# Storing split output weights in DRAM in the first batch row and loading them in the second (Mamba-2 layer, one core)

## The chip, the cores and the metric

One NeuronCore of a Trainium2 chip runs the whole program. The metric is device time in microseconds (us) of one execution. Engines are named as the profile names them: PE (TensorE matmuls), DVE (VectorE), ACT (ScalarE), POOL (GpSimd) and SP (SyncE, which here only issues DMA transfers). L911 is line 911 of the kernel before.

## What is computed

The reference is one Mamba-2 block and one gated feed-forward block, each with a residual and a layer norm, on 2 batch rows of 512 tokens with 512 features. The part that matters here is the end of the Mamba-2 block, the product with the output weights:

```python
yg = y * jax.nn.silu(gate)
yg_g = yg.reshape(Bsz, S, NG, GROUP)               # 8 groups of 1024 channels
rstd = jax.lax.rsqrt(jnp.mean(jnp.square(yg_g), axis=-1, keepdims=True) + EPS)
out = (yg_g * rstd).reshape(Bsz, S, INTER) * norm_w
return out @ out_proj_w.T                          # 8192 channels -> 512 features
```

The scale norm_w belongs to a channel, so the kernel multiplies it into the rows of out_proj_w. Neither of them depends on the batch row.

## The kernel before, in words

**Units and steps.** The work of the Mamba-2 block is cut into U = 16 units: unit u is group u % 8 of batch row u // 8, so units 0 to 7 are the first row and 8 to 15 the second. Each unit has CPB = 4 steps of 128 tokens; step n is u * 4 + q. All engines run a loop over the 64 steps, each with its own hand-written order, and meet through semaphores. While step n of a unit does the scan, the projections of the next unit run between: `jobs_of(n)` (L238) gives five lists j[0] to j[4] of jobs, 18 jobs per unit ("c" for a convolved tile, "g" for a gate tile). In unit 15 the jobs are the start of the feed-forward block instead ("x" transposes normalised rows, "f" is a feed-forward tile).

**Three passes.** fp32 products are done as three fp32r products of split operands: every operand is a high part (rounded) and a low part (the rest). For the weights of the projections ACT rounds (L609), POOL subtracts (L504). A ring of NW = 5 slots holds them: SP loads the piece five jobs on when PE has finished a job (`load_piece`, L299; the issue is L318), and ACT splits it as soon as it has evacuated the job two later (L669).

**Output weights.** Per unit they are 128 x 8 x 512 numbers, 2.1 MB. `load_wo(u)` (L371) loads them raw, in four transfers, into the second half of wo (`wo_raw`), at step q = 0, once PE has done the output product of the unit before (semaphore out_mm). At q = 1, `scale_wo` on ACT (L697, L700) writes wo[:, 0] = rounded(raw * norm_w), eight instructions in two blocks of four; `scale_wo` on DVE (L908, L911) writes wo[:, 1] = raw * norm_w - wo[:, 0] over the raw weights, eight instructions in one block. Semaphores wo_hi and wo_lo count them. Both are done for every unit, though the second row's weights are those of the first.

**Output product.** `project_out(n - 1)` (L1117) runs on PE during step n: eight matmuls high x high (L1124), eight low x high (L1127), eight high x low (L1130), the last eight waiting for wo_lo one by one. It needs y_hi (ACT L679), y_lo (POOL L540); ahead of it `square_sum` (L1134, L1136) needs DVE's sums (L870), which need ACT's squares (L684). `late(n)` (L253) is true at q = 1 of units 0 to 14: there the output product comes after the projection job j[3], at all other steps before it. The dictionary `at` (L268) follows the same order and gives each job one of three PSUM banks in turn.

**Around it.** At the end of a step PE does the transposes of the next x (L1147) and the products with the decayed scores (L1232), which wait for DVE's score products (L865). In DVE's order at q = 1: second exponents (L857), `scale_wo`, mean square (L895), scores (L865), sum of the output (L905). In unit 15 PE transposes the rows of the first layer norm (L1093), ACT copies them (L648), DVE makes the low parts (L795), and L1084 of the feed-forward waits for those. One DMA queue, SP's, carries all transfers in the order of issue in the code.

Of the kernel before, what the change touches and what calls it, by code (L numbers as in the profile page):

```python
# [7 lines left out]
F32 = mybir.dt.float32  # L8
# [5 lines left out]
P = 128  # L14
B, S, DM = 2, 512, 512
TOK = B * S
NCH = TOK // P
CPB = S // P
G, HG, HD = 8, 16, 64
NH = G * HG  # L20
GC = HG * HD
XT = GC // P
# [10 lines left out]
U = B * G  # L33
# [10 lines left out]

def build(nc, hid_t, hid_rows, w_pieces, w_dt, conv_wb, chan, dt_bias, w_out, ffn_gate, ffn_up, ffn_down,
          neg_heads, identity, tri, last_row, out, cs_rows, ecs_rows, stat_rows, sums):
    with ExitStack() as ctx:
        def sb(name, shape, dtype=F32):
            return ctx.enter_context(nc.sbuf_tensor(name, shape, dtype))  # L50
# [12 lines left out]
        def sem(name):  # L63
            return ctx.enter_context(nc.semaphore(name))
# [4 lines left out]
        wo_room, wo = sb_shared(("wo_room", [P, 2, XT, DM], F32), ("wo", [P, 2, XT, DM], F32R))  # L69
        yhl = sb("yhl", [P, 2, XT, P], F32R)  # L70
# [68 lines left out]
        wo_in = [sem(f"wo_in{i}") for i in range(4)]  # L139
        wo_hi = sem("wo_hi")  # L140
        wo_lo = sem("wo_lo")
        gst_in = [sem("gst_in0"), sem("gst_in1")]
        csg_in = sem("csg_in")
        cpar_in = [sem("cpar_in0"), sem("cpar_in1")]
# [48 lines left out]
        out_mm = sem("out_mm")  # L193
# [58 lines left out]

        def late(n):  # L253

            return n % CPB == 1 and n // CPB + 1 < U

        IN_STEPS = 10
        tail = [("f", i, x) for i in range(IN_STEPS, FT) for x in range(2)]
# [13 lines left out]
        def bank(job):  # L272
            return ring[at[job] % NRING]
# [24 lines left out]
        def _(sp):  # L298
# [21 lines left out]
            def load_after(job):  # L320

                if job in piece and piece[job] + NW < len(pieces):
                    load_piece(piece[job] + NW)
# [24 lines left out]
            def load_chan(u):  # L348
                if u >= 2:
                    sp.wait_ge(xd_done, CPB * (u - 1))  # L350
                    sp.wait_ge(wo_lo, XT * (u - 1))
                sp.dma_start(chp[:, u % 2, :, :], chan[u % G]).then_inc(chan_in[u % 2], 16)

            def load_gst(u):
# [14 lines left out]
                sp.dma_start(csg[:, :, :], src[:, S_CS, b * CPB:(b + 1) * CPB, :]).then_inc(csg_in, 16)  # L369

            def load_wo(u):  # L371
                if u:
                    sp.wait_ge(out_mm, CPB * u)
                else:
                    sp.wait_ge(stat_stored, 16)
                for i in range(4):
                    sp.dma_start(wo_room[:, 1, 2 * i:2 * i + 2, :], w_out[u % G, :, 2 * i:2 * i + 2, :]
                                 ).then_inc(wo_in[i], 16)

            sp.dma_start(hid_raw[:, 0:2, :], hid_t[:, 0:2, :]).then_inc(hid_in[0], 16)  # L380
            sp.dma_start(w_dt_raw, w_dt).then_inc(w_dt_in, 16)
# [50 lines left out]
            for n in range(NS):  # L432
                u, q = divmod(n, CPB)
                j = jobs_of(n)
                if n + 1 < NS:
                    load_e(n + 1)
                if n == CPB * (G - 1):

                    sp.wait_ge(gate_mm, gno(G - 1, XT - 1))
                    for h in range(2):  # L440
                        sp.dma_start(hid_room[:, 1, 2 * h:2 * h + 2, :], hid_t[:, 2 * h:2 * h + 2, S:2 * S]
                                     ).then_inc(hid_in[h], 16)
                if n == CPB * (U - 1):
                    sp.wait_ge(y_done, CPB * (U - 1))
                    for c in range(CPB):
                        sp.dma_start(rows[c], sums[:, c, :]).then_inc(rows_in, 16)
                for job in j[0]:
                    load_after(job)
                if q == 0:
                    if u + 2 < U:  # L450
                        load_cpar(u + 2)
                    if u + 1 < U:
                        load_gst(u + 1)
                        load_csg(u + 1)
                for job in j[1]:
                    load_after(job)
                if (n + 1) % CPB and n + 1 < NS:
                    load_ecs(n + 1)
                for job in j[2]:
                    load_after(job)  # L460
                if q == 1 and u + 1 < U:
                    load_chan(u + 1)
                if q == 0 and u:
                    load_wo(u)
                if CPB * (G - 1) < n <= CPB * G:
                    store_acc(n - 1 - CPB * (G - 1))
                for job in j[3]:
                    load_after(job)
                if CPB * (G - 1) + 1 < n <= CPB * G + 1:
                    reload_acc(n - 2 - CPB * (G - 1))  # L470
                for job in j[4]:
                    load_after(job)
# [129 lines left out]
        def _(act):  # L602
# [126 lines left out]
            for n in range(NS):  # L729
                u, q = divmod(n, CPB)  # L730
                j = jobs_of(n)
                if n == CPB * (G - 1):
                    for h in range(2):
                        act.wait_ge(hid_in[h], 32)
                        act.activation(hid[:, 0, 2 * h:2 * h + 2, :], hid_room[:, 1, 2 * h:2 * h + 2, :], ACT.Copy
                                       ).then_inc(hid_hi, 1)
                flush()
                if q == 1:
                    act.wait_ge(chan_in[u % 2], 16 * (u // 2 + 1))
                    scale_wo(u, 0, XT // 2)  # L740
                evacuate(j[0])
                if n:
                    y_rounded(n - 1)
                    y_square(n - 1)
                if q == 1:
                    scale_wo(u, XT // 2, XT)
                flush()
                evacuate(j[1])
                evacuate(j[2])
                if n + 1 < NS:  # L750
                    rectified(n + 1, 0)
                    flush()
                    rectified(n + 1, 1)
                    decays(n + 1)
                evacuate(j[3])
                evacuate(j[4])
# [8 lines left out]
        def _(dve):  # L765
# [210 lines left out]
            for n in range(NS):  # L976
                u, q = divmod(n, CPB)
                j = jobs_of(n)
                if n == CPB * (G - 1):
                    for h in range(2):  # L980
                        dve.wait_ge(hid_hi, 2 + h + 1)
                        dve.tensor_tensor(hid[:, 1, 2 * h:2 * h + 2, :], hid_room[:, 1, 2 * h:2 * h + 2, :],  # L982
                                          hid[:, 0, 2 * h:2 * h + 2, :].bitcast(F32), ALU.subtract
                                          ).then_inc(hid_lo, 1)
                scaled_x(n)
                if n:
                    finish_y(n - 1)
                evacuate(j[0])
                b_and_c(n)
                if q:  # L990
                    off_diagonal(n)
                evacuate(j[1])
                if n:
                    squares(n - 1)
                if n + 1 < NS:
                    if q == CPB - 1:
                        group_sums(u + 1)
                    exponents(n + 1, 0)
                evacuate(j[2])
                if q < CPB - 1:  # L1000
                    state(n)
                if n + 1 < NS:
                    exponents(n + 1, 1)
                if q == 1:
                    scale_wo(u, 0, XT)
                if n:
                    mean_square(n - 1)
                scores(n)
                if n:
                    add_out(n - 1)  # L1010
                if n == CPB * (U - 1):
                    dve.wait_ge(rows_in, 16 * CPB)
                    layernorms(0)
                evacuate(j[3])
                evacuate(j[4])
                if n > CPB * (U - 1) + 1:
                    dve.wait_ge(acc_done, n - 1)
                    layernorms(n - CPB * (U - 1) - 1)
# [32 lines left out]
        def _(pe):  # L1051
# [65 lines left out]
            def project_out(n):  # L1117
                u, q = divmod(n, CPB)
                job = ("p", n)
                pe.wait_ge(y_hi, n + 1)  # L1120
                pe.wait_ge(wo_hi, XT * (u + 1))
                ring_free(job)
                for t in range(XT):
                    pe.matmul(bank(job)[:, :], yhl[:, 0, t, :], wo[:, 0, t, :], start=(t == 0), stop=False)  # L1124
                pe.wait_ge(y_lo, n + 1)
                for t in range(XT):
                    pe.matmul(bank(job)[:, :], yhl[:, 1, t, :], wo[:, 0, t, :], start=False, stop=False)  # L1127
                for t in range(XT):
                    pe.wait_ge(wo_lo, XT * u + t + 1)
                    mm = pe.matmul(bank(job)[:, :], yhl[:, 0, t, :], wo[:, 1, t, :], start=False,  # L1130
                                   stop=(t == XT - 1))
                mm.then_inc(out_mm, 1)
# [167 lines left out]
```

## Time and profile before

| | |
|---|---|
| median of 3 runs | 1874.85 us (1873.73 to 1877.54) |
| the profiled execution, its own time | 1875.61 us |
| span of the profiled execution | 1873.8 us |
| mean granted TensorE clock | 0.984 of full speed |
| PE busy | 1792.4 us, 96% |
| DVE, ACT, POOL busy | 1345.6, 1185.9, 890.0 us |
| transfers of SP's queue | 231.28 MB, 40.4% of 16 engines' span |

How to read it: the profile is of one execution; its times count from the span's start. A timeline row gives start, duration, engine, line, operation, output and inputs with their shapes, the number of like instructions merged into the row, and in square brackets the idle time of the engine before it with what ended it. Matmuls are pipelined, so a row's duration overlaps the next row's start: distances are taken from start to start. A busy PE is not PE at its peak.

### The profile page before, as it was taken

Reading aid. Unit: us, or ns where it says so; the run is one execution under the profiler, and the core shown is the slowest. Engines: PE = TensorE matmul, PEld = TensorE weight load, DVE = VectorE, ACT = ScalarE, POOL = GpSimd, SP = SyncE. Lnnn points to the kernel's source line nnn. Section 1 sums busy time; section 2 is a strip of 40 time slices with the busy share of each in tenths; the row PEclk is TensorE's granted clock in tenths of the full one; section 3 lists DMA queues with packets and bytes.
Section 4 is the critical chain, followed back from the end, with each engine's and each line's share of the span. In section 5 each row is a group of like instructions: output and inputs, shape, how many; then the busy total and the mean of one; then the engine's idle time right before and its main releaser. Section 6 shows DMA issues by size and latency. Waiting matters only on the chain. (4 is left out here: it accounts for less than half of the span.)

```text
span 1873.8 us, 25738 instructions
## 1 busy us (share of the span) xinstructions
PE 1792.4 (96%) x9648; PEld 1420.1 (76%) x9648; DVE 1345.6 (72%) x1624; ACT 1185.9 (63%) x1466; POOL 890.0 (47%) x637
## 2 busy tenths in 40 slices
PE   7889999999999999799999999999999999898998
PEld 6678787887878787678788787878787877686583
DVE  4787878878787878687887878787879787653121
ACT  4776767676767677576767676767777776541120
POOL 3345555555545545445555554545555454353040
PEclk9999999999999999899999999999999998898999
DMA  4833435353534343343535353535343453333030
GB/s 150 244 104 98 149 107 167 102 170 99 163 105 156 91 156 107 113 153 122 176 102 172 102 167 96 158 107 158 92 152 115 116 158 113 96 96 103 18 98 23
DMA packets 166524, 232.93 MB, mean 124 GB/s; under 512 B 26272, under 2 KB 98592, under 8 KB 166144
## 3 DMA queue, kind: packets, MB, share of 16 engines
q1 hardware_dynamic: 166400, 231.28, 40.4%
q8 instruction: 78, 1.28, 0.3%
q14 instruction: 46, 0.38, 0.1%
HBM read 224.94 MB, written 6.29 MB: 123 GB/s over the span
## 5 line engine op out<-in xcount | busy, mean ns | idle before, releaser
L1084 PE MATMUL ring<-hid,w 128*128 128x512 f32 (+1 forms) x3984 | 970.2, 398 | 19.2 <-DVE hid L982 10.7
L1084 PEld LDWEIGHTS ring<-hid,w 128*128 128x128 f32 (+1 forms) x3984 | 743.9, 189 | 192.9 <-issue 24.6
L504 POOL TENSOR_TENSOR w<-w_room,w 128x512 fp32r<-128x512 f32 (+1 forms) x332 | 426.0, 1288 | 523.9 <-ACT w L609 522.4
L777 DVE SCALAR_TENSOR_TENSOR cacc<-ring,cpar,cacc 128x511 f32<-128x511 f32 (+2 forms) x480 | 359.1, 748 | 209.2 <-ACT cacc L619 194.2
L619 ACT ACTIVATE cacc<-ring,cpar 128x512 f32<-128x512 f32 x160 | 123.9, 774 | 235.9 <-PE ring L1084 195.7
L609 ACT ACTIVATE w<-w_room 128x512 fp32r<-128x512 f32 (+1 forms) x332 | 203.7, 620 | 3.9 <-DMA w_room<-w_pieces 3.9
L689 ACT ACTIVATE E<-E 128x1024 f32<-128x1024 f32 x128 | 135.2, 1056 | 94.0 <-DVE E L857 93.9
L627 ACT ACTIVATE xc<-cacc 128x512 f32<-128x512 f32 x160 | 102.5, 641 | 115.0 <-DVE cacc L777 115.0
L1130 PE MATMUL ring<-wo,yhl 128*128 128x512 f32 x512 | 148.0, 406 | 10.3 <-DVE wo L911 10.2
L857 DVE TENSOR_TENSOR E<-E,pM 128x1024 f32<-128x1024 f32 x128 | 155.2, 1213 | 1.7
L540 POOL TENSOR_TENSOR yhl<-y,yhl 128x1024 fp32r<-128x1024 f32 x64 | 154.2, 2409 | 3.3 <-ACT yhl L679 3.3
L548 POOL TENSOR_TENSOR small<-small 128x1 f32<-128x1 f32 x64 | 35.1, 549 | 248.8 <-DVE small L895 248.7
L865 DVE TENSOR_TENSOR E<-E,pM 128x1024 f32<-128x1024 f32 x128 | 150.0, 1214 | 0.0
L684 ACT ACTIVATE ysq<-y 128x1024 f32<-128x1024 f32 x64 | 143.1, 2235 | 0.0
L518 POOL TENSOR_TENSOR xD<-xc,chp 128x1024 f32<-128x1024 f32 x64 | 121.5, 1898 | 45.4 <-DVE pB L828 45.4
L1232 PE MATMUL pB<-E,xdt 128*64 128x128 f32 x2048 | 125.9, 276 | 14.8 <-DVE E L865 14.8
L818 DVE TENSOR_TENSOR xdt<-pA,gst 128x1024 f32<-128x1024 f32 x64 | 78.1, 1220 | 81.8 <-PE pB L1232 59.8
L1130 PEld LDWEIGHTS ring<-wo,yhl 128*128 128x128 f32 x512 | 96.0, 188 | 53.6 <-DVE wo L911 36.7
L1124 PE MATMUL ring<-wo,yhl 128*128 128x512 f32 x512 | 136.5, 410 | 0.0
L526 POOL TENSOR_TENSOR xds<-xdt,gst 128x1024 f32<-128x1024 f32 x48 | 91.4, 1905 | 91.6 <-DVE xdt L818 91.6
L1232 PEld LDWEIGHTS pB<-E,xdt 128*64 128x64 f32 x2048 | 110.5, 137 | 26.9 <-DVE E L865 18.6
L695 ACT ACTIVATE E<-E 128x1024 f32<-128x1024 f32 x128 | 128.5, 1051 | 0.7
(103 smaller groups left out, 2191.2 us busy)
## 6 DMA issues: line engine op xcount, KB each, us to landing
w_room<-w_pieces SPq DMA_DIRECT2D x288, 256.0 KB, 2.9
E<-cs_rows SPq DMA_DIRECT2D x128, 512.0 KB, 4.7
wo_room<-w_out SPq DMA_DIRECT2D x64, 512.0 KB, 5.3
ecsb<-ecs_rows SPq DMA_DIRECT2D x96, 256.0 KB, 4.4
w_room<-ffn_gate SPq DMA_DIRECT2D x20, 256.0 KB, 3.1
w_room<-ffn_up SPq DMA_DIRECT2D x20, 256.0 KB, 3.2
wo_room<-hid_t SPq DMA_DIRECT2D x2, 1024.0 KB, 6.1
acc<-hid_rows SPq DMA_DIRECT2D x8, 256.0 KB, 3.6
```

What stands on the lines that cost most here:

```text
L504: pool.tensor_tensor(w[:, k, 1, :, 0:r], w_room[:, k, 1, :, 0:r], w[:, k, 0, :, 0:r].bitcast(F32), ALU.subtract).then_inc(w_lo, 1)
L540: pool.tensor_tensor(yhl[:, 1, :, :], y[:, :, :], yhl[:, 0, :, :].bitcast(F32), ALU.subtract).then_inc(y_lo, 1)
L609: act.activation(w[:, k, 0, :, 0:r], w_room[:, k, 1, :, 0:r], ACT.Copy).then_inc(w_hi, 1)
L684: act.activation(ysq_lt.rearrange("p l t -> p t l"), y[:, :, :], ACT.Square, scale=GC ** -0.5).then_inc(sq_done, 1)
L689: act.activation(ev, ev, ACT.Relu, scale=-1.0).then_inc(relu_done, 1)
L777: dve.scalar_tensor_tensor(out=o, in0=bank(job)[:, 0:S - d], scalar=cpar[:, u % 2, t, TAPS - 1 - d:TAPS - d], in1=o, op0=ALU.mult, op1=ALU ...
L857: dve.tensor_tensor(ev, ev, col.unsqueeze(2).broadcast_to((P, HALF, P)), ALU.subtract).then_inc(seg_done, 1)
L865: dve.tensor_tensor(ev, ev, cbm.unsqueeze(1).broadcast_to((P, HALF, P)), ALU.mult).then_inc(score_done, 1)
L1084: mm = pe.matmul(bank(job)[0:r, :], w[:, wslot(job), x, k, 0:r], hid[:, v, k, :], start=(i == 0), stop=(i == len(passes) - 1))
L1124: pe.matmul(bank(job)[:, :], yhl[:, 0, t, :], wo[:, 0, t, :], start=(t == 0), stop=False)
L1130: mm = pe.matmul(bank(job)[:, :], yhl[:, 0, t, :], wo[:, 1, t, :], start=False, stop=(t == XT - 1))
L1232: mm = pe.matmul(pB[k % 2 * HD:(k % 2 + 1) * HD, k // 2 * P:(k // 2 + 1) * P], xdt[:, k, :], E[:, n % 2, k, :], start=True, stop=True)
```

## The change

The first batch row computes the split weights as before and stores both parts of each unit in a new DRAM tensor of 8 x 128 x 2 x 8 x 512 numbers, at step q = 2. The second row loads the two parts from there, four transfers of 1 MB per unit, the high part once PE has finished the second pass of the previous unit's last output product (new semaphore hi_read), the low part once it has finished the third (out_mm). ACT's and DVE's `scale_wo` don't run in the second row, PE waits for the transfers instead, and `late` is true only in units 0 to 7.

```diff
         def late(n):
-            return n % CPB == 1 and n // CPB + 1 < U
+            return n % CPB == 1 and n // CPB < G
...
-                    sp.wait_ge(wo_lo, XT * (u - 1))
+                    sp.wait_ge(wo_lo, XT * min(u - 1, G))
...
             def load_wo(u):
+                if u >= G:
+                    for v in range(2):
+                        sp.wait_ge([hi_read, out_mm][v], CPB * u)
+                        sp.wait_ge(wo_stored, 32 * G)
+                        for i in range(2):
+                            sp.dma_start(wo[:, v, 4 * i:4 * i + 4, :].bitcast(F32),
+                                         wo_pieces[u % G, :, v, 4 * i:4 * i + 4, :]).then_inc(wo_in[2 * v + i], 16)
+                    return
                 if u:
                     sp.wait_ge(out_mm, CPB * u)
+                    sp.wait_ge(wo_stored, 32 * u)
...
+            def store_wo(u):
+                sp.wait_ge(wo_hi, XT * (u + 1))
+                sp.wait_ge(wo_lo, XT * (u + 1))
+                for v in range(2):
+                    sp.dma_start(wo_pieces[u, :, v, :, :], wo[:, v, :, :].bitcast(F32)).then_inc(wo_stored, 16)
...
                 for job in j[2]:
                     load_after(job)
+                if q == 2 and u < G:
+                    store_wo(u)
...
-                if q == 1:
+                if q == 1 and u < G:
                     act.wait_ge(chan_in[u % 2], 16 * (u // 2 + 1))
                     scale_wo(u, 0, XT // 2)
...
-                if q == 1:
+                if q == 1 and u < G:
                     scale_wo(u, XT // 2, XT)
...
-                if q == 1:
+                if q == 1 and u < G:
                     scale_wo(u, 0, XT)
...
-                pe.wait_ge(wo_hi, XT * (u + 1))
+                if u < G:
+                    pe.wait_ge(wo_hi, XT * (u + 1))
+                else:
+                    pe.wait_ge(wo_in[0], 16 * (u + 1))
+                    pe.wait_ge(wo_in[1], 16 * (u + 1))
...
-                    pe.matmul(bank(job)[:, :], yhl[:, 1, t, :], wo[:, 0, t, :], start=False, stop=False)
+                    mm = pe.matmul(bank(job)[:, :], yhl[:, 1, t, :], wo[:, 0, t, :], start=False, stop=False)
+                mm.then_inc(hi_read, 1)
                 for t in range(XT):
-                    pe.wait_ge(wo_lo, XT * u + t + 1)
+                    if u < G:
+                        pe.wait_ge(wo_lo, XT * u + t + 1)
+                    elif t % 4 == 0:
+                        pe.wait_ge(wo_in[2 + t // 4], 16 * (u + 1))
...
+    wo_pieces = nc.dram_tensor("wo_pieces", [G, P, 2, XT, DM], F32, kind="Internal").ap()
```

## Rows read from the trace of the kernel before

**Rows 1.** The page's busy times: engine, us, share of the span, instructions.

```profile
PE 1792.4 (96%) x9648; PEld 1420.1 (76%) x9648; DVE 1345.6 (72%) x1624; ACT 1185.9 (63%) x1466; POOL 890.0 (47%) x637
```

**Rows 2.** PE's waits, 905 to 1598 us: who, for whom, us, times, longest.

```profile
PE pB L1232 <- DVE E L865: 6.7, 7, 1.0
PE ring L1130 <- DVE wo L911: 4.5, 28, 0.2
```

**Rows 3.** Timeline of PE, step q = 1 of unit 10.

```profile
1120.01 1.88 PE L1210 MATMUL pA<-xds,bT 128*128 128x512 f32 x4
...
1128.37 1.34 PE L1130 MATMUL ring<-wo,yhl 128*128 128x512 f32 x4
1129.86 0.50 PE L1130 MATMUL ring<-wo,yhl 128*128 128x512 f32 x1 [0.16 <-DVE wo L911]
...
1134.18 1.97 PE L1232 MATMUL pB<-E,xdt 128*64 128x128 f32 x32 [0.96 <-DVE E L865]
```

**Rows 4.** Timeline of PE, step q = 2 of unit 10.

```profile
1146.57 1.88 PE L1210 MATMUL pA<-xds,bT 128*128 128x512 f32 x4
1148.29 0.28 PE L1136 MATMUL pB<-small,ysq 128*128 128x1 f32 x2
...
1153.97 5.60 PE L1084 MATMUL ring<-hid,w 128*128 128x512 f32 x24
1159.41 1.03 PE L1147 MATMUL pA<-ident,xc 128*128 128x128 f32 x8
```

**Rows 5.** Timeline of DVE, step q = 1 of unit 10.

```profile
1118.85 1.21 DVE L870 TENSOR_REDUCE ysq<-ysq 128x128 f32<-128x1024 f32 x1
...
1126.42 5.38 DVE L911 SCALAR_TENSOR_TENSOR wo<-wo_room,chp,wo 128x512 fp32r<-128x512 f32 x8
...
1131.79 2.34 DVE L865 TENSOR_TENSOR E<-E,pM 128x1024 f32<-128x1024 f32 x2
```

**Rows 6.** PE's waits, 1598 to 1720 us (unit 15).

```profile
PE ring L1130 <- DVE wo L911: 0.8, 5, 0.2
```

**Rows 7.** Timeline of ACT, step q = 1 of unit 15.

```profile
1609.98 2.52 ACT L700 ACTIVATE wo<-wo_room,chp 128x512 fp32r<-128x512 f32 x4
```

**Rows 8.** Timeline of PE, step q = 1 of unit 15.

```profile
1608.34 1.91 PE L1093 MATMUL ring<-ident,sg 128*128 128x128 f32 x8
1614.36 8.59 PE L1084 MATMUL ring<-hid,w 128*128 128x512 f32 x24 [4.10 <-DVE hid L795]
```

**Rows 9.** Timeline of SP's issues in unit 10; a row's duration is that of the issues.

```profile
1104.14 0.33 SPq L318 DMA_DIRECT2D w_room<-w_pieces  x1
...
1146.77 13.17 SPq L318 DMA_DIRECT2D w_room<-w_pieces  x3
...
1156.88 0.33 SPq L318 DMA_DIRECT2D w_room<-w_pieces  x1
```

**Rows 10.** DMA issues, us to landing: at 1104.14, at 1156.88, the store at 55.16.

```profile
w_room<-w_pieces SPq DMA_DIRECT2D x1, 256.0 KB, 6.7
...
w_room<-w_pieces SPq DMA_DIRECT2D x1, 256.0 KB, 2.5
...
stat_rows<-wo_room SPq DMA_DIRECT2D x1, 2048.0 KB, 7.8
```

**Rows 11.** Stretches: us, busy us of five engines, PE clock, DMA share, GB/s.

```profile
1103.00:1109.00 6.00, 6.00 (x49) 5.12 (x50) 1.28 (x2) 4.60 (x6) 2.03 (x2) 1.00 1.00 369
...
56.00:62.00 6.00, 3.40 (x12) 2.48 (x12) 5.01 (x8) 5.31 (x9) 2.56 (x2) 0.88 1.03 376
...
1147.00:1148.00 1.00, 1.00 (x4) 0.51 (x3) 0.77 (x2) 1.00 (x3) 1.00 (x1) 1.00 1.01 231
```

**Rows 12.** Timeline of PE: third pass of the output product, step q = 0 of unit 10.

```profile
1099.42 1.98 PE L1130 MATMUL ring<-wo,yhl 128*128 128x512 f32 x8
```

**Rows 13.** Timeline of ACT: two splits of weight pieces, unit 10.

```profile
1113.70 0.61 ACT L609 ACTIVATE w<-w_room 128x512 fp32r<-128x512 f32 x1
...
1166.03 0.62 ACT L609 ACTIVATE w<-w_room 128x512 fp32r<-128x512 f32 x1
```

More of the change, by code:

```diff
@@ L46, in build @@
 def build(nc, hid_t, hid_rows, w_pieces, w_dt, conv_wb, chan, dt_bias, w_out, ffn_gate, ffn_up, ffn_down,
-          neg_heads, identity, tri, last_row, out, cs_rows, ecs_rows, stat_rows, sums):
+          neg_heads, identity, tri, last_row, out, cs_rows, ecs_rows, stat_rows, sums, wo_pieces):
     with ExitStack() as ctx:
@@ L141, in build @@
         wo_lo = sem("wo_lo")
+        wo_stored = sem("wo_stored")
+        hi_read = sem("hi_read")
         gst_in = [sem("gst_in0"), sem("gst_in1")]
@@ L1296 @@
     sums = nc.dram_tensor("sums", [P, CPB, DM], F32, kind="Internal").ap()
-    build(nc, *args, out, cs_rows, ecs_rows, stat_rows, sums)
+    wo_pieces = nc.dram_tensor("wo_pieces", [G, P, 2, XT, DM], F32, kind="Internal").ap()
+    build(nc, *args, out, cs_rows, ecs_rows, stat_rows, sums, wo_pieces)
     r = run_bass_kernel_spmd(nc, [arrays], core_ids=[0])
```

## The prediction

> **What bounds the kernel now.** I read the page's busy times first: TensorE is busy for 96% of the span, and no other engine is near that [rows 1]. So time can come only out of TensorE's gaps, or out of stretches where its matmuls stand further apart than they need. PE's waits come next, cut to the stretch that holds the steps q = 1 of units 8 to 14, in the second batch row. Two kinds recur there: L1130 on DVE's L911, 28 times, and L1232 on DVE's L865, 7 times [rows 2]: four and one per unit.
>
> PE's timeline shows the place in unit 10 [rows 3]. In the third pass of the output product four matmuls of L1130 run together; each of the other four waits for its own L911, one every 0.66 us. At the end of the step L1232 waits 0.96 us more, until DVE has done the score products.
>
> What would the stretch take without waits? Step q = 2 has the same pieces, undisturbed [rows 4]: from the start of L1210 to the end of the output product 7.40 us (1146.57 to 1153.97), one projection job 2.72 (half of 1153.97 to 1159.41), L1147 1.03. Laid behind q = 1's L1210 at 1120.01, they bring L1232 to 1131.2. It starts at 1134.18 [rows 3]. A unit loses **2.97 us**: 2.0 by the four L911, 0.96 by L865.
>
> DVE's rows tell why [rows 5]: its eight L911 stand in one block of 5.38 us ahead of the two score products (L865).
>
> **The change, part by part.**
>
> Removed: in units 8 to 15 eight L700 on ACT and eight L911 on DVE. PE's waits for L911 go. DVE can start L865 where the block began, at 1126.42, and has it done at 1128.8; that is what could be late next, and PE comes to L1232 2.4 us after it. So the step gets its 2.97 us: 7 x 2.97 = **20.8 us** for units 8 to 14.
>
> Unit 15 never was `late`, and its step q = 1 is filled otherwise. Five of its L1130 wait for L911 [rows 6]; at the 0.5 us that one costs above, 2.5 us. Besides, four L700 (2.52 us from 1609.98 [rows 7]) stand on ACT ahead of L648, the copies of transposed rows, on which L795 and then PE's L1084 at 1614.36 wait. PE's transposes (L1093) were done at 1610.25 [rows 8], so without the L700 copies, L795 and L1084 come about 2.1 us earlier. **4.6 us** together. These L1084 ran below their usual speed (8.59 us for 24 [rows 8], against 5.60 [rows 4]); a shorter gap before them may give up to 3 us more, or nothing. I take nothing.
>
> Moved: with `late` false PE does units 8 to 14's output product at q = 1 before the projection job j[3], as it does at q = 2; it then needs y_hi, y_lo and the square sums 2.8 us earlier. Tightest are the square sums: L870 is done at 1120.06 [rows 5] and L1136 would ask at 1121.73 (1120.01 plus the 1.72 between L1210 and L1136 [rows 4]). That is 1.7 us of cover, with ACT, which feeds L870, not yet counted as relieved. The ring shifts by one job; the bank that the output product takes was read long before. Cost 0.
>
> Added on TensorE: one semaphore increment per output product, and four waits where there were nine. Nothing. Added on SP: two issues at q = 2 in units 0 to 7, with waits for wo_hi and wo_lo. They stand behind the load at 1146.77 (its place in unit 10 [rows 9]), 15 us after the last L911 ended; no weight-piece load queues behind an open wait. The wait for wo_stored comes in the next unit, long after the store. In units 8 to 15 load_wo waits for hi_read and then, as before, for out_mm; behind it stand loads that wait for PE's next jobs anyway. Cost 0.
>
> Added on the DMA queue, the one real price: 4.19 MB stored in each of 8 units, and 4.19 MB loaded where 2.10 were. What SP issues behind a big transfer lands behind it: the weight piece issued at 1104.14, right after the raw weights [rows 9], took 6.7 us to land, a usual one 2.5 [rows 10]. So the question is whether pieces still reach ACT's split (L609) in time.
>
> (a) Loads, units 8 to 14. While raw weights stream, the queue moves 369 GB/s at a busy share of 1.00 [rows 11]: 2.10 MB more take 5.7 us. The first half starts 1.98 us sooner, at the beginning of the third pass instead of its end (as in [rows 12]). The piece lands 3.7 us later, at 1114.6. ACT splits it at 1113.70 now [rows 13], and could at about 1113.3 once the L700 ahead of it are gone. It would wait 1.3 us. Behind it on ACT stand L679 (y_hi) and L684 (squares), which feed L870: inside the 1.7 us of cover. Cost 0, and PE loses what goes beyond 1.7. The weights themselves land by about 1114, ahead of PE's request at 1121.7.
>
> (b) Stores, units 0 to 7. The nearest row is the store of the statistics, 2 MB from SBUF: 7.8 us to landing [rows 10], the queue moving 376 GB/s [rows 11]. At that rate 4.19 MB take 11.1 us. Behind the piece issued at 1146.77 they start near 1149.5 and end near 1160.6. The piece issued at 1156.88 [rows 9] then lands near 1162 instead of 1159.4; ACT splits it at 1166.03 [rows 13]. Cost 0, with 4 us in hand.
>
> The other end for both prices is a microsecond with full engines that moved 231 GB/s [rows 11], many short rows. The big transfers are nearest, so I take theirs; 231 prices the second rival. Below nothing I see no end: neither transfer takes other work away.
>
> **Sum.** 20.8 + 4.6 = 25.4 us. The profiled execution took 1875.61 us (span 1873.8): 1850.2. The median of the runs shown is 0.8 lower: 1849.5 is my number.
>
> **Rivals.**
>
> First, a wait takes the removed one's place: PE is freed of L911 but L1232 still finds L865 undone. For it: that wait is there in all seven units [rows 2]. Against it: the 2.4 us by which L865 would be early. It gives back 7 x 0.96: about 1856. Chance 0.06.
>
> Second, on the slower side: the new transfers, 16 and 8 KB per partition, run far below the big ones shown and hold the weight pieces up in front of ACT. At 231 GB/s 4.19 MB take 18.2 us. The piece behind a load lands 10.5 us later than now (18.2 - 5.7 - 2.0), at 1121.4, 8.1 late; less the cover, 6.4 x 7 = 45 us. The piece behind a store lands near 1169.7, 3.7 late; with the same cover 2.0 x 8 = 16. Less the gain of 25.4: about 1911. It decides from about 270 GB/s down: there the load alone takes 15.4 us, the piece is 5.3 late and a unit loses 3.6. For it: no row has such a layout. Against it: both big transfers at 369 and 376. Chance 0.08.
> The Trainium skill ("DMA: Bandwidth & Descriptors", section "Latency and other measured facts") reports 207 GB/s for tiles of 16 KiB per partition between HBM tensors at a row pitch of 512 KiB, and less at wider powers of two. The new tensor's pitch is 32 KB, a power of two that it doesn't list; were the page's rate to hold here, the result would by an estimate be slower still than this rival's. No run so far shows that pitch.
>
> Third, the change doesn't do what it says: PE waits at the output product for the loaded parts as long as it did for the computed ones. It asks for the second part some 24 us after the load begins; 4.19 MB would have to run at 175 GB/s, or begin late. Then about 1875. Chance 0.03.
>
> **How the numbers follow.** My forecast has 0.83. Its own spread: 3 us less by unit 15's matmuls and a little in the steps; up to 1 us more in each of seven units if ACT's wait is not quite covered: 1845 to 1857. The range takes in the first rival with a few such waits: 1845 to 1860; the other two, 0.11, stay outside. A measurement of this kernel can tell about 0.2%, 3.7 us, from no change. Forecast and first rival are faster: 0.89; third the same: 0.03; second slower: 0.08.
>
> **What would show it.** In the changed profile, units 8 to 14 should have no wait at L1130 or L1232 and a step q = 1 shorter by 3 us; units 0 to 7 should keep theirs, and be no longer. A piece behind the store should land in about 5 us, one behind the load in about 10, with ACT's L609 waiting on DMA about 1 us per unit of the second row. I am wrong if PE waits on POOL's L504 (weight pieces late) in either row, on L870 at L1136, or on the loads of wo.

## The result, and the profile after

The changed kernel takes 1844.1 us (median of 4 runs, 1842.93 to 1848.01); the kernel before, beside it, 1874.29 (1873.6 to 1877.54). The ratio is 0.9839, 95% interval 0.982 to 0.9858: faster by 30.2 us, where I had forecast 25.4. It lies 0.9 us below my range. The spans of the two profiled executions are 1873.8 and 1841.9.

Line numbers have moved: L1104 was L1084 (projections), L1148, L1151 and L1158 were L1124, L1127 and L1130 (the three passes of the output product), L1238 was L1210, L1164 L1136, L1175 L1147, L1260 L1232, L885 L865, L890 L870, L629 L609, L815 L795. In the experiments lines move again by a few; a row's output and inputs tell which line of these it is.

The page of the changed kernel, busy times and SP's queue (packets, MB, share of 16 engines):

```profile
PE 1773.3 (96%) x9648; PEld 1415.3 (77%) x9648; DVE 1302.0 (71%) x1560; ACT 1149.2 (62%) x1402; POOL 890.5 (48%) x637
...
q1 hardware_dynamic: 168704, 281.61, 47.2%
```

Beside [rows 1] PE's share is the same 96% of a shorter span: it was the bound and still is. The queue moves 50.3 MB more, 8 x 4.19 stored and 8 x 2.10 more loaded.

PE's waits in the changed kernel over units 8 to 14 (905 to 1577 us) and into unit 15, the answer to [rows 2]:

```profile
PE pA L1238 <- DVE bT L864: 3.8, 1, 3.8
PE pB L1164 <- DVE ysq L890: 0.4, 1, 0.4
```

Both are in step q = 0 of unit 15. The second is a wait of L1136's kind, one of my signs of being wrong; it is 0.4 us in a step that the change leaves alone, and PE comes to it sooner because L1238 ends sooner there (3.50 us against 3.75). The 28 waits for L911 and the 7 for L865 are gone. Step q = 1 of unit 10 on PE, beside [rows 3]:

```profile
1114.65 1.88 PE L1238 MATMUL pA<-xds,bT 128*128 128x512 f32 x4
1116.38 0.28 PE L1164 MATMUL pB<-small,ysq 128*128 128x1 f32 x2
...
1120.24 1.98 PE L1158 MATMUL ring<-wo,yhl 128*128 128x512 f32 x8
1122.06 2.89 PE L1104 MATMUL ring<-hid,w 128*128 128x512 f32 x12
1124.78 1.04 PE L1175 MATMUL pA<-ident,xc 128*128 128x128 f32 x8
1125.75 1.97 PE L1260 MATMUL pB<-E,xdt 128*64 128x128 f32 x32
```

From L1238 to L1260 it is 11.10 us; before it was 14.17 (1120.01 to 1134.18). That is 3.07 per unit, 21.5 in seven, against 20.8 forecast. DVE in the same step, beside [rows 5]:

```profile
1113.11 1.21 DVE L890 TENSOR_REDUCE ysq<-ysq 128x128 f32<-128x1024 f32 x1
...
1120.23 2.34 DVE L885 TENSOR_TENSOR E<-E,pM 128x1024 f32<-128x1024 f32 x2
```

The scores end at 1122.6, 3.2 us before PE asks for them.

The transfers. In unit 4 the two stores (2 MB each, issued at 542.20) and the weight piece behind them (issued at 551.89), and in unit 10 the piece behind the load (issued at 1098.79), each with its us to landing; then the rates while both stream (unit 10, unit 4):

```profile
wo_pieces<-wo SPq DMA_DIRECT2D x2, 2048.0 KB, 11.2
...
w_room<-w_pieces SPq DMA_DIRECT2D x1, 256.0 KB, 4.7
...
w_room<-w_pieces SPq DMA_DIRECT2D x1, 256.0 KB, 9.8
```

```profile
1097.00:1107.00 10.00, 10.00 (x72) 8.38 (x71) 4.67 (x7) 5.87 (x8) 3.71 (x3) 1.00 1.01 417
...
543.00:554.00 11.00, 11.00 (x51) 8.96 (x50) 7.08 (x9) 8.40 (x10) 1.89 (x3) 1.00 1.02 412
```

So 417 and 412 GB/s, more than the 369 and 376 of [rows 11], and pieces that land about as forecast (5 and 10 us). ACT's waits for pieces in units 8 to 14 are small:

```profile
ACT w L629 <- DMA w_room<-w_pieces: 2.9, 4, 1.7
```

What remains is unit 15. From L1232 to L1232, step 60 (q = 0) went from 19.47 to 16.96 us and step 61 (q = 1) from 42.17 to 34.76: 9.9 us where I had 4.6. PE there, beside [rows 8]:

```profile
1563.01 3.50 PE L1238 MATMUL pA<-xds,bT 128*128 128x512 f32 x4 [3.81 <-DVE bT L864]
...
1588.99 5.78 PE L1104 MATMUL ring<-hid,w 128*128 128x512 f32 x24 [2.10 <-DVE hid L815]
1594.62 1.88 PE L1238 MATMUL pA<-xds,bT 128*128 128x512 f32 x4
...
1600.20 1.98 PE L1158 MATMUL ring<-wo,yhl 128*128 128x512 f32 x8
1602.02 5.61 PE L1104 MATMUL ring<-hid,w 128*128 128x512 f32 x24
```

The same places in the kernel before:

```profile
1583.86 3.75 PE L1210 MATMUL pA<-xds,bT 128*128 128x512 f32 x4 [3.81 <-DVE bT L844]
...
1622.78 1.88 PE L1210 MATMUL pA<-xds,bT 128*128 128x512 f32 x4
...
1628.37 1.23 PE L1130 MATMUL ring<-wo,yhl 128*128 128x512 f32 x3
...
1632.74 5.65 PE L1084 MATMUL ring<-hid,w 128*128 128x512 f32 x24
```

And two stretches behind the gap before the feed-forward, in the kernel before and in the changed one (columns as in [rows 11]; the seventh number is PE's clock):

```profile
1616.00:1618.00 2.00, 2.00 (x7) 1.52 (x6) 0.55 (x1) 0.00 (x0) 0.00 (x0) 0.50 0.00 0
```

```profile
1590.00:1592.00 2.00, 2.00 (x10) 1.61 (x9) 1.19 (x2) 0.00 (x0) 0.00 (x0) 1.00 0.04 7
```

The gap before the feed-forward shrank from 4.10 to 2.10 us and the third pass from 4.37 to 1.82: 4.6 us of work and waiting, as forecast. The 24 L1104 after the gap take 5.63 from start to start where they took 8.42: 2.8 us of clock. That is what this one execution shows: in the profiles of e2, e3, e4 and e9 below, with the same gap (2.09 to 2.20 us), a low stretch of 3.4 us still follows it, the 24 take 7.2 us and step 61 is 36.3 to 36.4, so there the clock gives 1.2. Step 60 has the same 3.81 us gap in both kernels, and the change touches nothing in it; it won 2.5 us all the same.

### The profile page after: what moved, and what is told of

It is laid out like the page before. It is cut to its first block, busy times and chain, and to the rows that moved or that the text cites. A ratio compares the mean times of both kernels' runs of the same rounds, so it can differ in the third digit from the quotient of the medians.

```text
span 1841.9 us, 25681 instructions
## 1 busy us (share of the span) xinstructions
PE 1773.3 (96%) x9648; PEld 1415.3 (77%) x9648; DVE 1302.0 (71%) x1560; ACT 1149.2 (62%) x1402; POOL 890.5 (48%) x637
## 4 chain that ended last, share of the span: by engine, by line
PE 52%; DVE 1%; ACT 0%; issue 0%; POOL 0%; POOLq 0%; DVEq 0%
PE ring L1104 27%; PE ring L1124 4%; PE ring L1148 4%; PE pB L1260 4%; PE ring L1151 3%; PE ring L1158 3%; PE pA L1224 2%; PE pA L1238 2%; PE pA L1175 2%; PE pM L1218 0%; PE pB L1164 0%; ACT ysq L704 0%; DVE pB L848 0%; PE pM L1219 0%; DVE cacc L942 0%
## 5 line engine op out<-in xcount | busy, mean ns | idle before, releaser
L1104 PE MATMUL ring<-hid,w 128*128 128x512 f32 (+1 forms) x3984 | 963.5, 396 | 17.9 <-DVE hid L1002 10.7
L1104 PEld LDWEIGHTS ring<-hid,w 128*128 128x128 f32 (+1 forms) x3984 | 741.1, 189 | 187.8 <-issue 22.0
L629 ACT ACTIVATE w<-w_room 128x512 fp32r<-128x512 f32 (+1 forms) x332 | 203.9, 620 | 7.8 <-DMA w_room<-w_pieces 7.8
L885 DVE TENSOR_TENSOR E<-E,pM 128x1024 f32<-128x1024 f32 x128 | 149.8, 1211 | 0.0
L1158 PE MATMUL ring<-wo,yhl 128*128 128x512 f32 x512 | 136.7, 397 | 4.9 <-DVE wo L931 4.9
L1148 PE MATMUL ring<-wo,yhl 128*128 128x512 f32 x512 | 134.4, 405 | 0.0
L1260 PE MATMUL pB<-E,xdt 128*64 128x128 f32 x2048 | 125.9, 276 | 8.1 <-DVE E L885 8.1
L1151 PE MATMUL ring<-wo,yhl 128*128 128x512 f32 x512 | 126.5, 389 | 0.0
L1260 PEld LDWEIGHTS pB<-E,xdt 128*64 128x64 f32 x2048 | 110.5, 137 | 19.7 <-DVE E L885 10.2
```

Source lines behind the costliest of these rows:

```text
L629: act.activation(w[:, k, 0, :, 0:r], w_room[:, k, 1, :, 0:r], ACT.Copy).then_inc(w_hi, 1)
L885: dve.tensor_tensor(ev, ev, cbm.unsqueeze(1).broadcast_to((P, HALF, P)), ALU.mult).then_inc(score_done, 1)
L1104: mm = pe.matmul(bank(job)[0:r, :], w[:, wslot(job), x, k, 0:r], hid[:, v, k, :], start=(i == 0), stop=(i == len(passes) - 1))
L1151: mm = pe.matmul(bank(job)[:, :], yhl[:, 1, t, :], wo[:, 0, t, :], start=False, stop=False)
L1260: mm = pe.matmul(pB[k % 2 * HD:(k % 2 + 1) * HD, k // 2 * P:(k // 2 + 1) * P], xdt[:, k, :], E[:, n % 2, k, :], start=True, stop=True)
```

## The experiments

Times of the kernel before beside these runs: 1875.51 us (e1 to e4), 1874.73 (e5 to e8), 1874.7 (e9 to e11), 1876.16 (e12 to e14).

**e1, unit 15 as before.** `splits(u)` stands where `u < G` stood; the counts of wo_lo and wo_hi follow it.

```diff
+        def splits(u):
+            return u < G or u == U - 1
```

> The changed kernel, but unit 15 again loads raw weights and splits them on ACT and DVE; units 8 to 14 load both parts. Theory: what the change gains in units 8 to 14 is 3.07 us per unit, 21.5 in all, and stands by itself: step q = 1 of these units 23.47 us from L1232's place to the next, time about 1852.8 us (1874.3 - 21.5). What unit 15 gained beyond my 4.6 us (9.9 in the trace) is TensorE's granted clock; if the clock follows from the shorter gap, unit 15 here is as long as before and the time is 1852 to 1854. Rival: the long low-clock stretches of the kernel before were chance, tied to nothing in unit 15's work; then unit 15 is shorter here too, by up to 5 us, and the time is down to 1848.

Measured: 1852.5 us (1851.08 to 1853.93), ratio 0.9875 (0.9862 to 0.9889). Units 8 to 14 show 23.47 us for step q = 1, step 61 is as long as before (42.26), so the number fits the theory. But step 60 is 16.95 here too, with all of unit 15 in its old form. The 2.5 us of step 60 are not unit 15's.

**e2, unit 15 alone.**

```diff
+        def splits(u):
+            return u < U - 1
```

> The other half alone: only unit 15 loads both parts, units 8 to 14 load raw weights and split them as before (all eight stores stay). Theory: 4.6 us by the work that is gone (2.1 the L700 ahead of the copies, 2.5 the L911) and, if the shorter gap keeps the clock up, some 3 to 5 more: time 1864.4 to 1867. Rival (chance): 4.6 only, about 1869.7, with low-clock stretches as long as in the kernel before. Units 8 to 14 stay at 26.54 us for step q = 1. The stores alone cost nothing in either theory; if they did, units 0 to 7 would show it as more than 98.9 us per unit.

Measured: 1869.23 us (1868.79 to 1870.51), ratio 0.9966 (0.9952 to 0.9979). The time lies above my range, at the rival's figure. Step 61 is 5.8 us shorter: 4.6 of work and waiting plus 1.2 of clock, less than I had allowed; the low stretch behind the gap lasts 3.4 us where it lasted 6.8. Step 60 is 19.29, the old length. Units 0 to 7, which store, keep their lengths: the stores cost nothing.

**e3, DVE's block kept, its results awaited by nobody.**

```diff
                 if q == 1 and u < G:
                     scale_wo(u, 0, XT)
+                elif q == 1:
+                    for i in range(4):
+                        dve.wait_ge(wo_in[i], 16 * (u + 1))
+                    for t in range(7):
+                        dve.scalar_tensor_tensor(out=cacc[:, u // (U - 1), :], in0=wo[:, 1, t, :].bitcast(F32),
+                                                 scalar=chp[:, u % 2, 1, t:t + 1], in1=wo[:, 0, t, :].bitcast(F32),
+                                                 op0=ALU.mult, op1=ALU.subtract).then_inc(scratch, 1)
+                        dve.wait_ge(scratch, 7 * (u - G) + t + 1)
```

> The changed kernel, but DVE still does seven instructions of L911's form in one block at its old place in units 8 to 15, into a scratch tile; nobody waits for their results. PE's waits for L911 stay removed. Theory: the score products stand behind the block (5.3 to 6 us), so L1232's wait takes the place of the removed ones, and step q = 1 of units 8 to 14 is back to about 26.5 us: only 0 to 0.5 us of 3.07 per unit are kept, time 1864 to 1871 (unit 15 keeps most of its gain, since its scores are not awaited). Rival: what cost time was PE's own waits (2.0 of 3.0 per unit, as I priced them in the prediction); then 2.0 per unit are kept, step q = 1 is 24.5 and the time about 1851.

Measured: 1870.29 us (1867.99 to 1871.23), ratio 0.9969 (0.9957 to 0.9981). Its waits of PE over units 8 to 14, then PE and DVE in unit 10:

```profile
PE pB L1269 <- DVE E L886: 16.3, 7, 2.3
```

```profile
1129.79 1.03 PE L1184 MATMUL pA<-ident,xc 128*128 128x128 f32 x8
1133.16 1.12 PE L1269 MATMUL pB<-E,xdt 128*64 128x128 f32 x8 [2.34 <-DVE E L886]
```

```profile
1125.17 5.47 DVE L1031 SCALAR_TENSOR_TENSOR cacc<-wo,chp 128x512 f32<-128x512 f32 x7
1130.68 0.16 DVE L916 TENSOR_SCALAR small<-pB 128x1 f32<-128x1 f32 x1
1130.76 2.35 DVE L886 TENSOR_TENSOR E<-E,pM 128x1024 f32<-128x1024 f32 x2
```

PE no longer waits for any low part, yet step q = 1 is 25.86 us: 0.67 of 3.07 are kept, and the wait stands at the scores, 2.34 us each time. The block is as long as the real one (5.47 us against 5.38); what is kept is that DVE comes to it 0.9 us sooner (5.51 us behind the start of L1238's matmuls, 6.41 before). Of that 0.5 is a wait of DVE for ACT ahead of the block, 0.74 us in the kernel before and 0.20 here, where ACT has no L700 (its share was not tested apart):

```profile
1121.92 2.31 DVE L777 SCALAR_TENSOR_TENSOR cacc<-ring,cpar,cacc 128x511 f32<-128x511 f32 x3 [0.74 <-ACT cacc L619]
```

```profile
1120.68 2.32 DVE L798 SCALAR_TENSOR_TENSOR cacc<-ring,cpar,cacc 128x511 f32<-128x511 f32 x3 [0.20 <-ACT cacc L640]
```

In units 10, 12 and 14 the clock falls behind this wait for 3.4 us and step q = 2 is 1.6 us longer; in the other four it doesn't. The loss was DVE's block on the way to the scores; PE's waits inside the third pass only said where it was felt first. Splitting it into 2.0 and 0.96, as I had, was bookkeeping of one delay.

**e4, the old order.** `late(n)` as in the kernel before.

> The changed kernel with the late rule of the kernel before, so in units 8 to 14 the output product stays behind the projection j[3] at q = 1. Theory: PE has no gap in these steps in either order, so the order is worth nothing: step q = 1 23.47 us, time as the changed kernel, 1843 to 1846. Rival: part of the gain is the move itself; then the step is longer by 0.5 us or more and the time above 1848.

Measured: 1845.6 us (1844.55 to 1846.86), ratio 0.9839 (0.9825 to 0.9852). Step q = 1 is 23.52 us: the move is worth nothing. In unit 15, where this kernel does what the changed one does, the 24 L1104 behind the gap ran partly at the lower clock all the same:

```profile
1589.42 7.39 PE L1104 MATMUL ring<-hid,w 128*128 128x512 f32 x24 [2.09 <-DVE hid L815]
1596.65 1.88 PE L1238 MATMUL pA<-xds,bT 128*128 128x512 f32 x4
```

**e5, ACT's blocks kept.** Eight activations of L700's form at their old places in units 8 to 15, into a tile that nobody reads.

```diff
+            def scale_scr(u, a, b, k):
+                for t in range(a, b):
+                    act.activation(cacc[:, k, :], xc[:, u % 2, t, :], ACT.Identity, scale=chp[:, u % 2, 1, t:t + 1]
+                                   ).then_inc(scratch, 1)
+                    act.wait_ge(scratch, XT * (u - G) + t + 1)
```

> The changed kernel, but ACT still does its eight instructions of L700's form in two blocks at their old places in units 8 to 15, into a scratch tile that nobody reads. Theory: in units 8 to 14 ACT's blocks never held PE (the piece behind the load even waits less), so step q = 1 stays at 23.5 us; in unit 15 the second block stands ahead of the copies of the transposed rows and PE's feed-forward matmuls start 2 to 2.5 us later, with 0 to 3 us of clock on top: time 1846 to 1850. Rival: ACT's relief is part of the 3.07 us; then step q = 1 is 24 us or more and the time above 1851.

Measured: 1849.24 us (1847.8 to 1850.08), ratio 0.986 (0.9845 to 0.9875). Units 8 to 14 don't move. In unit 15, ACT and then PE:

```profile
1585.84 2.98 ACT L726 ACTIVATE cacc<-xc,chp 128x512 f32<-128x512 f32 x4
1588.85 1.08 ACT L669 ACTIVATE hid<-ring 128x512 fp32r<-128x512 f32 x2
```

```profile
1590.82 8.48 PE L1116 MATMUL ring<-hid,w 128*128 128x512 f32 x24 [4.68 <-DVE hid L827]
```

The block ahead of the copies costs 2.6 us of gap (4.68 against 2.10; the stand-in takes 2.98 us where the four L700 took 2.52), and the matmuls behind the longer gap run at the lower clock again: step 61 is 5.3 us longer than in the changed kernel's profile, 3.6 longer than in e4's. With DVE's block gone, ACT's part of the gain is in unit 15 alone, and 1.1 to 2.7 us of it comes by way of the clock.

**e6, a copy behind the load.** Here 2.1 MB more go through the queue ahead of the next weight piece.

```diff
+                    if u > G:
+                        sp.wait_ge(copied, 16 * (u - G))
+                    sp.dma_start(wo_copy, wo_pieces[u % G, :, 0, :, :]).then_inc(copied, 16)
                     return
```

> The changed kernel with one more transfer right behind each unit's load of wo in the second row: a copy of 2.1 MB from DRAM to DRAM, which nobody reads. It measures the cover that I priced at 1.7 us. Theory: the weight piece issued next lands 5.7 us later (at the load's rate) to 11 us (at half of it), ACT waits that much at its split, and PE loses all beyond the cover, 4 to 9 us per unit in step q = 1 or the next: time 1872 to 1908. Rival: the piece is needed by PE only five jobs on, so ACT's wait is made up before PE feels it and the time stays below 1850.

Measured: 1873.31 us (1867.34 to 1876.79), ratio 0.9987 (0.9977 to 0.9998): nearly the whole gain gone. ACT's waits from 905 us on, and PE's over units 8 to 14:

```profile
ACT w L634 <- DMA w_room<-w_pieces: 42.8, 8, 7.4
```

```profile
PE pB L1169 <- DVE ysq L895: 16.9, 7, 3.7
```

PE waits where I had said it would, at the square sums. Unit by unit ACT waits 7.38, 6.09, 6.08, 6.13, 6.16, 4.67 and 6.03 us and PE 3.70, 2.42, 2.42, 2.46, 2.49, 1.05 and 2.36, always 3.6 to 3.7 less. That is the cover, where I had 1.7. I had read mine off the end of L870 [rows 5], but L870 stood waiting in DVE's own order there, not for ACT: in unit 10 of the kernel before ACT's squares were done at 1117.42, 1.43 us before DVE began it.

```profile
1115.17 2.25 ACT L684 ACTIVATE ysq<-y 128x1024 f32<-128x1024 f32 x1
```

Those 1.4 us are cover too. Besides, ACT without its L700 begins the squares 0.4 us earlier (5.25 us before PE's L1238 in the changed kernel's units without a wait, 4.85 before). The changed kernel uses at most 1.7 of it. The steps lose more than PE's wait (4.3 us in unit 9 for 2.4), since the clock falls after these gaps in five of the seven units.

**e7 and e8, e10 and e11: the clock held up.** Useless matmuls go into PE's long gaps, in the changed kernel (e7, e10) and in the kernel before (e8, e11).

```diff
+            def warm(job, k):
+                ring_free(job)
+                for _ in range(k):
+                    pe.matmul(bank(job)[:, 0:P], ident[:, :], triu[:, :], start=True, stop=True)
```

> The changed kernel with short useless matmuls (128x128, into a bank that the next job overwrites) in PE's long gaps: 84 in the 10.7 us gap at the start of step 28, 30, 26, 7 and 15 in the gaps of steps 60 and 61, 58 in the 7.5 us gap before the last output product. PE does not come to the end of a gap sooner; what can change is the granted clock after it. Theory: the clock stays at the higher level, steps 60 and 61 take about 14.9 and 32.2 us instead of 16.96 and 34.76, and the time falls by 6 to 9 us to about 1836. Rival: the clock falls anyway, and the time stays at 1843 to 1846.

> The kernel before with the same useless matmuls (84; 30; 26, 6 and 31; 58). Theory: with the clock held up in both, the difference between this run and e7_after_warm is the work alone: 21.5 in units 8 to 14, 2.1 and 2.6 in unit 15, 26.2 together; the 4 to 6 us that my sum was short of the result are clock and go to both. So about 1862 here. Rival: the missing 4 to 6 us are work that I overlooked in unit 15; then the difference stays at 30 to 32 us.

Measured: 1854.26 us (e7, ratio 0.9887, 0.9874 to 0.9901) and 1882.05 (e8, 1.0036, 1.0023 to 1.0048). One such product is two instructions and takes 0.223 us, twice what I had reckoned, so they outlast the gaps, and both kernels are slower; my 1836 and 1862 are both missed. But the clock stays up from unit 1 on (mean 0.996 in both), and the difference answers the question: 27.8 us by the medians. Step by step it is 21.45 in units 8 to 14 and 5.95 in step 61, and of the latter 1.5 is the larger overrun in e8 (31 products in a gap of 4.1 us against 15 in one of 2.1). That leaves 25.9 for the work alone, and step 60 takes 17.41 in both.

> As e7_after_warm with about half as many useless matmuls (46; 16; 14, 4 and 8; 32), at the 0.223 us that one took there, so that they end before the gaps do. Theory: the clock stays up as in e7, and without the overrun step 28 takes about 35 us, step 60 about 14.5, step 61 about 31.5: time about 1833.5, faster than both kernels. Rival: the clock is held only because PE was never idle at all; then it falls in some of the short rests and the time is 1838 to 1844.

> The kernel before with the same (46; 16; 14, 3 and 17; 32). Theory: about 1859.5, and the difference to e10 is the work alone, 26.2 us (21.5 + 2.1 + 2.6), where the kernels as they stand differ by 30.2. Rival: overlooked work; then the difference is 30 us or more here too.

Measured: 1844.67 us (e10, 0.9844, 0.983 to 0.9857) and 1867.95 (e11, 0.9969, 0.9959 to 0.998). e10 is no faster than the changed kernel, against my theory; e11 is 8.4 us over my figure, and 6.8 below the kernel before. In e11 the clock never falls in these steps; in e10 it fell in two rests that were left. PE in steps 60 and 61 of e10:

```profile
1564.66 0.38 PE L1169 MATMUL pB<-small,ysq 128*128 128x1 f32 x2 [1.90 <-DVE ysq L890]
1564.90 3.44 PE L1153 MATMUL ring<-wo,yhl 128*128 128x512 f32 x8
...
1588.36 7.39 PE L1104 MATMUL ring<-hid,w 128*128 128x512 f32 x24 [1.94 <-DVE hid L815]
```

With L1238 at full speed PE is earlier at L1164, finds the square sums undone and rests 1.90 us; the first pass behind it runs slowed (3.44 us against 2.08). The difference e11 to e10, 23.3 where I expected 26.2, has this in it (1.6 in step 60 and about as much in step 61); without it, it is near the 26 of the work. No version faster than the changed kernel came of this.

**e9, e12, e13, e14: step 60 moved.** A few useless products in step 58 push everything behind them: 6 and 10 in the changed kernel, 12 and 6 in the kernel before.

```diff
+                if n == CPB * (U - 1) - 2:
+                    warm(j[0][0], 10)
                 run(j[0])
```

> The changed kernel with six useless 128x128 matmuls on PE in step 58, 1.35 us, so that everything after is that much later and nothing else is changed. Step 60 has the same 3.81 us gap in every kernel so far; where the clock fell 2.5 to 2.9 us after the gap's start it stayed low for 10.2 us and the step took 19.3 to 19.5 us (the kernel before, e2, e3), where it fell 3.8 to 4.1 us after it, for 3.4 us, and the step took 16.95 us (the changed kernel, e1, e4, e5). Theory: the position of the gap in time decides; 1.35 us later the clock falls about 2.6 us after the gap's start, the step is back at 19.4 us and the time about 1848 (1844.1 + 1.35 + 2.5). Rival: it is the work of units 8 to 14 that decides; then the step stays at 16.95 and the time is 1845.5.

> The changed kernel with ten useless matmuls in step 58 (2.2 us later; e9 had 1.34 us, and there the clock fell 3.4 us after the start of step 60's gap, not yet early enough to decide). Theory (position in time): the clock falls about 1.8 to 2.5 us after the start of the gap, stays low for some 10 us and step 60 takes 19.3 to 19.5 us; time about 1844.1 + 2.2 + 2.5 = 1849, or 1.6 more with step 61 as in e9. Rival (the work before it decides): step 60 stays at 16.95 us and the time is 1846.5 to 1848.

> The kernel before with twelve useless matmuls in step 58 (2.7 us later). Theory (position): the clock falls before the gap has begun to matter or more than 3 us after its start, stays low for 3.4 us only and step 60 takes 16.95 us instead of 19.47; the 2.7 us are won back and the time is about 1874.9, no slower than the kernel before. Rival (the work of units 8 to 14 decides): step 60 stays at 19.3 to 19.5 us and the time is about 1877.4.

> The kernel before with six useless matmuls in step 58 (1.34 us later). Theory (position): the fall comes 1.5 us after the start of the gap, the low stretch is still 10 us, step 60 19.3 to 19.5 us and the time about 1876. Rival (the work of units 8 to 14 decides): the same, so this run alone tells nothing; it is the middle point of the two shifts of the kernel before.

Measured: e9 1847.37 us (0.9858, 0.9845 to 0.9872), e12 1850.14 (0.986, 0.9845 to 0.9875), e13 1876.23 (1.0002, 0.9993 to 1.0012), e14 1877.37 (1.0003, 0.9994 to 1.0013). The same 3.81 us gap in all kernels without useless products in it, in the order in which the clock fell after its start:

| kernel | clock falls, us after the gap's start | low for, us | step 60, us |
|---|---|---|---|
| e12, changed, 2.2 later | 1.94 | 10.2 | 19.01 |
| e2 | 2.50 | 10.2 | 19.29 |
| e3 | 2.56 | 10.2 | 19.31 |
| before | 2.84 | 10.2 | 19.47 |
| e9, changed, 1.3 later | 3.43 | 3.4 | 16.93 |
| e4 | 3.76 | 3.4 | 16.96 |
| e13, before, 2.7 later | 3.96 | 3.4 | 16.95 |
| e1 | 3.99 | 3.4 | 16.95 |
| e5 | 4.04 | 3.4 | 16.95 |
| changed | 4.07 | 3.4 | 16.96 |
| e6 | 4.83 | 6.8 | 18.79 |
| e14, before, 1.3 later | 5.15 | 6.8 | 18.93 |

Stretches of e12 and of e13 around the low clock (columns as in [rows 11]; the seventh is PE's clock):

```profile
1564.00:1575.00 11.00, 8.52 (x17) 5.03 (x18) 8.27 (x11) 5.46 (x5) 6.17 (x4) 0.53 0.72 220
```

```profile
1587.00:1591.00 4.00, 3.61 (x4) 1.04 (x4) 1.31 (x3) 2.82 (x2) 3.53 (x2) 0.57 0.80 257
1591.00:1598.00 7.00, 6.87 (x36) 5.67 (x38) 6.65 (x9) 4.53 (x5) 0.55 (x1) 1.00 0.39 99
```

In these profiles position decides. Moving the changed kernel's step by 2.2 us makes it long; moving that of the kernel before by 2.7 makes it short, and wins back what the shift costs (e13's median over 10 runs is that of the kernel before). The work of units 8 to 14 is not changed in either. e9 missed my theory and came out as its rival had it, 16.93 us: the clock fell at 3.43 us and not at the 2.6 that I had expected. e14 missed it too, with a third outcome that e6 shows as well.
## Why the prediction was right and wrong

**The bound, and units 8 to 14: right.** PE was the bound; the loss of 2.97 per unit was 3.07 (the rows that I added up give 1131.16 and 3.02, so a part of the difference is my sum), the scores were early by more than the 2.4 us that I gave them, and e3 shows that DVE's block was its cause. The first rival (L865 takes the wait's place) is what e3 looks like; in the changed kernel it doesn't occur.

**The transfers: right.** Cost 0 for stores and loads; e2 has the stores without the gain and no loss by them. The cover was 3.7 us and not 1.7, on the safe side, since I took a row that waited for DVE as one that waited for ACT. The second rival's mechanism is real, as e6 shows at 4.3 us in a typical unit, but the new layout didn't cause it: 412 and 417 GB/s. The Trainium skill's 207 GB/s ("DMA: Bandwidth & Descriptors", section "Latency and other measured facts"), stated for copies between HBM tensors at a row pitch of 512 KiB, isn't met by these stores and loads at 32 KB: the trace shows twice that rate.

**The move of the output product: right**, cost 0 (e4).

**Unit 15's work: right.** 2.0 for the L700 and 2.55 for the L911, 4.6 as forecast.

**The step that failed** is the sentence "a shorter gap before them may give up to 3 us more, or nothing. I take nothing." I had seen that L1084 ran slowed behind the gap, priced it at 0 to 3, and took the zero end. It gave 2.8 us in the profiled execution, and 1.2 in the profiles of e2, e3, e4 and e9. My range had room for up to 3 us there, but I had counted the clock in this one place only. Step 60, whose rows show the same fall behind a 3.81 us gap, I left as it was, because the change touches nothing in it. It moved by 21.5 us, and that alone gave it 2.5. The low stretch behind the gap before the last output product was shorter by 3.4 us as well (1.1 us from the last L1232 to the end). Work and clock make 26.1 and 6.4, near the 32.0 by which the spans differ; the first is my sum and 0.7 more, the second what put the time below the range. By the medians, 30.2 us, some 4 us are left for the clock; how it divides there isn't shown. With the clock held up the difference is near 26 (e7, e8, with the overrun taken off), so no other work of that size was overlooked.

What stays open: why the fall comes at these moments, and whether the 2.5 us of step 60 would hold in every execution. All profiles of kernels with the same position of step 60 agree, but each is one execution; in step 61, which does the same work in both, the changed kernel and e4 don't (34.76 and 36.40).

## What to carry to other kernels

A wait that a trace shows on the bounding engine names the place where a delay is felt, not its size: ask what the late engine does next, for the next wait may take all of it over (e3). Where a profile shows a stretch at the lower clock behind a gap, its price belongs into the range for every stretch that is moved in time, also where the change leaves the work alone. A small load issued behind a transfer of some megabytes on the same queue landed only after it here, 0.6 us behind the load, the stores and e6's copy; price the cover on the engine that splits or uses it before adding one.

## What the runs showed of the hardware

The same 3.81 us gap cost between 0 and 2.5 us more or less by where it lay in time, and the clock fell 0.6 and 0.8 us after rests of 1.90 and 1.94 us in e10, but not in e11, which has rests of the same lengths in the same two places. Behind e3's wait of 2.34 us it fell in three units of seven. A copy of 2.1 MB from DRAM to DRAM behind the load landed 15.6 to 17.8 us after its issue (e6). While 4.19 MB were stored from SBUF the queue moved 412 GB/s, and 417 while 4.19 MB were loaded.
